# The values of the tile before made directly behind the lower score, in an attention and quantised matmul kernel

**Profile.** How to read it: one execution, slowest core, us unless ns; L and a number is a source line. 1 busy time by engine, 2 the same in 40 slices (tenths; PEclk the granted TensorE clock), 3 DMA queues, 4 the chain that set the end, 5 groups by cost and what they waited for, 6 DMA issues and landing times.

```text
span 428.8 us, 7798 instructions
## 1 busy us (share of the span) xinstructions
PE 395.2 (92%) x2293; PEld 233.8 (55%) x2293; DVE 387.9 (90%) x803; ACT 324.8 (76%) x511; POOL 379.7 (89%) x215
## 2 busy tenths in 40 slices
PE   4568259999999999999999999999999999999996
PEld 3433035566656655555556665556555666666564
DVE  3797999999999999999999999999999998888675
ACT  2455557888788888888888888888788888888650
POOL 2566858899999999999999999999999999999952
PEclk9999587999999999999999999999999999999999
DMA  6902256679898787777778887777765556767642
GB/s 184 325 18 51 69 127 110 178 177 179 195 196 193 145 184 174 173 177 176 179 169 192 196 196 181 149 174 180 178 168 131 125 136 148 148 147 149 147 99 99
DMA packets 165396, 67.76 MB, mean 158 GB/s; under 512 B 131200, under 2 KB 165376, under 8 KB 165376
## 3 DMA queue, kind: packets, MB, share of 16 engines
q1 hardware_dynamic: 165376, 67.52, 67.7%
HBM read 18.22 MB, written 16.78 MB: 82 GB/s over the span
## 4 chain that ended last, share of the span: by engine, by line
PE 81%; DVE 13%; ACT 3%; DMA 1%; issue 1%; POOL 0%; SPq 0%; DVEq 0%; POOLq 0%; ACTq 0%
PE product L448 15%; PE product L450 15%; PE product L449 15%; PE result_bank L489 7%; PE result_bank L467 6%; PE result_bank L466 6%; PE result_bank L468 6%; PE result_bank L460 3%; PE turned L448 3%; PE turned L450 3%; PE turned L449 3%; DVE bn L1003 3%; DVE sums L1064 2%; DMA xs<-in_L_attn_hidden_states 1%; DVE z L1127 1%
## 5 line engine op out<-in xcount | busy, mean ns | idle before, releaser
L448 PE MATMUL product<-z_turned,w_hi 128*128 128x512 f16 x320 | 123.1, 385 | 9.8 <-ACT keys L649 9.0
L449 PE MATMUL product<-z_turned,w_hi 128*128 128x512 f16 x320 | 123.1, 385 | 0.0
L450 PE MATMUL product<-z_turned,w_lo 128*128 128x512 f16 x320 | 122.9, 384 | 0.0
L1064 DVE TENSOR_TENSOR_SCAN sums<-w,zero_bank 128x512 f32<-128x512 f32 x64 | 77.3, 1209 | 0.8 <-ACT w L642 0.8
L1078 DVE TENSOR_TENSOR_SCAN pooled<-keys,zero_bank 128x512 f32<-128x512 f32 x64 | 76.8, 1201 | 0.1
L855 POOL TENSOR_TENSOR keys<-keys,w 128x1024 f32<-128x1024 f32 x32 | 75.7, 2366 | 0.0
L466 PE MATMUL result_bank<-w_hi,d_turned 128*128 128x256 f16 x256 | 70.1, 274 | 0.0
L467 PE MATMUL result_bank<-w_hi,d_turned 128*128 128x256 f16 x256 | 70.0, 273 | 0.0
L468 PE MATMUL result_bank<-w_lo,d_turned 128*128 128x256 f16 x256 | 69.9, 273 | 0.0
L842 POOL TENSOR_TENSOR d_parts<-xd,d_parts 128x1024 f16<-128x1024 f32 x32 | 68.3, 2136 | 1.1 <-ACT d_parts L598 1.1
L675 ACT ACTIVATE z<-xs,z_bias,rs 128x256 f32 (+1 forms) x120 | 67.4, 589 | 2.1 <-DVE z_bias L1051 2.1
(11 more groups left out here) (109 smaller groups left out, 652.9 us busy)
## 6 DMA issues: line engine op xcount, KB each, us to landing
xs<-in_L_attn_hidden_states SPq DMA_DIRECT2D x32, 512.0 KB, 4.6
result<-xs SPq DMA_DIRECT2D x31, 512.0 KB, 4.8
d_turned<-d_parts SPq DMA_TRANSPOSE x32, 4.7
result<-xs SPq DMA_DIRECT2D x2, 256.0 KB, 2.2
z_turned<-z_parts SPq DMA_TRANSPOSE x30, 4.4
wka_nat<-in_L_attn_Wka SPq DMA_DIRECT2D x1, 256.0 KB, 2.9
w_nat<-in_L_attn_Wk SPq DMA_DIRECT2D x1, 256.0 KB, 3.1
w_nat<-in_L_ffn_weight SPq DMA_DIRECT2D x1, 256.0 KB, 6.0
```

The costliest lines, as they stand in the source:

```text
L448: pe.matmul(bank[:], w_hi[m][:, f, rows], turned[:, 0, :, f], start=(f == 0), stop=False)
L449: pe.matmul(bank[:], w_hi[m][:, f, rows], turned[:, 1, :, f], start=False, stop=False)
L450: last = pe.matmul(bank[:], w_lo[m][:, f, rows], turned[:, 0, :, f], start=False, stop=(f == H - 1))
L1064: dve.tensor_tensor_scan(sums[:, k % 2, h], w[:, k % 2, h], zeros, 0.0, ALU.add, ALU.add).then_inc(sum_done, 1)
```

**Old kernel.**

- time, median of 3: 430.51 us (430.33 to 431.11)
- the profiled execution: its own time: 430.57 us
- its span: 428.8 us
- mean granted TensorE clock: 0.978 of full speed
- busy: TensorE matmul: 395.2 us, 92%
- VectorE: 387.9 us, 90%
- GpSimd: 379.7 us, 89%
- ScalarE: 324.8 us, 76%

**Computes.**

```python
xn = layernorm(x)
# attention, with a second layernorm
h = layernorm(xn) * gamma + beta
keys = h @ Wk.T + bk
values = h @ Wv.T + bv
key_att = keys @ Wka.T + bka
w = exp(key_att / sqrt(256))
w = w / cumsum(w, axis=tokens)
attn = cumsum(w * keys, axis=tokens) * values
# feed-forward: x and the weight quantised in blocks of 32 to an fp6 grid
ffn = dequant(quant(xn)) @ dequant(quant(weight)).T + bias
result = x + attn + ffn
```

**Modification.** The two values of tile n-1 move to the front of TensorE's step: the lower one directly behind the lower score, the upper one behind the turn-back, both ahead of the upper score and the keys. The waits follow: the lower key now waits for the upper value of this step to be taken (`val1_done` n), and the upper value for the lower key of the step before to be taken. ScalarE takes the upper value in the middle of its step, behind the lower logarithm and the third normalising, and the upper weight behind the lower share. VectorE has its rows in a new order. No operation is added or left out.

```diff
--- before.py
+++ after.py
@@ -511,7 +511,7 @@
                             else:
                                 pe.wait_ge(s_wlo[VAL], 1)
                         if h == 0 and k > 1:
-                            wait(pe, val1_done, n - 1)
+                            wait(pe, val1_done, n)
                         else:
                             wait(pe, keys_done, 2 * (n - 1) + 1 + h)
                         product(G[2 * h + 1], KEY, h, z_turned[:, k % Z_RING], key_done)
@@ -522,9 +522,10 @@
                             wait(pe, attn0_done, n - 1)
                             if k == 1:
                                 pe.wait_ge(zlo_first, 4)
-                        elif runs(n, 0):
+                        elif k == 1:
                             wait(pe, keys_done, 2 * n + 1)
                         else:
+                            wait(pe, keys_done, 2 * (n - 1) + 1)
                             wait(pe, val1_done, n - 1)
                         product(T if h == 0 else G[1], VAL, h, z_turned[:, (k - 1) % Z_RING], val_done)
 
@@ -572,13 +573,13 @@
                     feed(1)
                 if 2 <= k < B:
                     score(0)
+                    value(0)
                     turn_back(0)
                     turn_back(1)
+                    value(1)
                     score(1)
                     key(0)
                     key(1)
-                    value(0)
-                    value(1)
                     feed(0)
                     feed(1)
                 if k >= B:
@@ -754,16 +755,16 @@
                     weight(0)
                     normalise(0)
                     normalise(1)
+                    log_sum(0)
+                    normalise(2)
+                    take_value()
+                    share(0)
                     weight(1)
-                    log_sum(0)
                     take_keys(0)
-                    share(0)
+                    normalise(3)
+                    log_sum(1)
                     take_keys(1)
-                    log_sum(1)
-                    normalise(2)
                     share(1)
-                    normalise(3)
-                    take_value()
                     guess()
                     z_high()
 
@@ -1217,17 +1218,17 @@
                         refine(s)
                 if 1 < k < B:
                     tile_stats()
+                    sum_weights(0)
                     finish(0)
-                    sum_weights(0)
+                    tile_mean_var()
+                    finish(1)
+                    subtract_log(0)
                     pool_keys(0)
-                    subtract_log(0)
                     sum_weights(1)
-                    finish(1)
-                    tile_mean_var()
                     radicand(0)
+                    attend()
+                    radicand(1)
                     subtract_log(1)
-                    radicand(1)
-                    attend()
                     halve()
                     pool_keys(1)
                     block_max()
```

**Effect.** The kernel now needs 4.1% more time.

The changed kernel takes 448.72 us (median of 4 runs, 446.95 to 449.36) against 430.81 us before; the ratio is 1.0408 with an interval of 1.0371 to 1.0444. The profiled execution took 446.95 us, its span is 445.1 us and its mean granted clock 0.965.

The account below looks back on a forecast made before the run. The prediction took TensorE to bound the kernel at 11.69 us a tile. A loop 0.78 us longer, over 29 tiles, costs 23 us; some 2.5 us for extra small rows brings the forecast to 456 us, range 445 to 464.

Parts of the forecast that it names:

- TensorE is full: TensorE, busy 92.97 of 93 us at full clock, bounds the kernel at 11.69 us a tile, with nothing idle to give.
- The loop: TensorE's lower key waits through ScalarE's upper value, VectorE's lower sum and TensorE's turn-back: 12.47 us against 11.69 a tile.
- A loss of 0.78 us in 29 tiles: TensorE stands still 0.78 us before each lower key, as the loop exceeds its 11.69 us; 23 us over 29 tiles.
- 2.5 us on top: On VectorE, every fourth tile's extra small rows delay its sum, and this goes round the loop: some 2.5 us.
- The milder rival: The loop fits; only VectorE's new wait for its upper weight shows, about 0.3 us a tile: 439 us; no separate chance given.

**Why the time came inside the range though a step was wrong.**

**The main cause.** In the changed kernel VectorE is the pacer, the engine whose own list of rows sets the time of a tile. The new order of rows puts three gaps of 0.29, 0.40 and 0.13 us into its list, which had no slack: four tiles took 46.98 us before and take 50.00 after, so each tile that also makes statistics is about 0.75 us longer. Over 21 such tiles the traces show 15.6 us, of 16.3 by which the spans differ. With the wait for the statistics moved behind the lower sum the kernel took 440.35 us instead of 448.72, with the upper weight put ahead of the lower share 439.92, with both 434.53, against about 430.7 before. TensorE's new order was the same in all three.

**What bounds the kernel before: incomplete.** The prediction said that TensorE is full, 92.97 of 93 us at full clock, with 11.69 us a tile, and that it alone bounds the kernel. It is full, and 11.69 us is its step in three cases of four; with the fourth, 11.90, the mean is 11.75. But VectorE, busy 90.65 of the 93 us, was counted only as a place where delays come from. Its rows follow one another with hardly a gap, wait for no other engine between 150 and 330 us, and also take 11.75 us a tile. So no part of a new gap there was free.

**The loop: the step that failed.** The prediction said that VectorE's lower sum stands behind the lower result addition, which waits for TensorE's turn-back, and so closed a loop of 12.47 us. In the changed list the sum stands ahead of that addition: the diff moves the addition's neighbour, not the addition, and it was misread. VectorE then waits for TensorE nowhere between 150 and 330 us, so the loop isn't closed. Two runs show both sides of this. With the upper value taken ahead of the lower logarithm, which cuts the supposed loop, TensorE's 17.8 us of waiting for the value vanished and came back as 17.7 us of waiting at the turn-back; the time stayed at 448.31 us. With the two VectorE rows put in the order that the prediction had assumed, the loop closed, took 12.55 us a tile where VectorE was otherwise free, and the kernel took 463.22 us. The sum round the loop was good to 0.08 us; it was the sum for another kernel.

**The size: near, for a reason not predicted.** 456 us were predicted, range 445 to 464, and 448.72 measured. A loss of 0.78 us in 29 tiles and 2.5 us on top were forecast, 25.5 us in all; measured were 17.9, from about 0.75 us in the 24 tiles with statistics. That both losses per tile are of like size is luck. A loop through TensorE would have lasted to the end; the traces show the last 91 us unchanged.

**The milder rival was the true mechanism in part.** The prediction's second choice was that the loop fits and only VectorE's new wait for its upper weight shows, at 0.3 us a tile and 439 us. That gap is 0.40 us, and closing it alone gave back 8.8 us, about what the rival had put it at. It did not see the other two: the lower sum's wait for the end of the statistics just ahead of it (0.29), and the difference that follows its logarithm too closely (0.13). The first was to be read in the code: the lower sum carries the wait on the statistics' semaphore, which showed no cost before, while the result addition stood between them.

**How the profile shows it.** TensorE's line says that it waits for ScalarE's upper value, ScalarE's says that it waits for VectorE's lower sum, and VectorE's says that it waits for ScalarE's weight, which comes behind a share that waited 0.53 us for VectorE's own difference, and for itself, never for TensorE. Follow such waits until an engine waits only for what its own rows set going; that one paces. Busy time alone does not name it: in the stretch with statistics TensorE is busy 250.25 of 262.9 us, VectorE 245.94. The Trainium skill's page "Perfetto Trace Analysis" ("Identifying the Most-Contended Engine") takes the occupancy of VectorE as a fair measure of how near it is to its limit, but says that matmul busy time is not a good one for TensorE. This trace agrees with the warning: at the rate of the kernel before, 1476 matmuls in 247.15 us, the 1480 after need 247.8 us and not 250.25, since back-to-back records of 0.38 us overlap (the next starts after 0.22) and separated ones do not. Even 247.8 us is more than VectorE's 245.94, so here only the waits tell which engine paces.

The Trainium skill's page "Perfetto Trace Analysis" ("Optimization Strategy") says to look for the gaps on the engine in question and for what they wait on. This case agrees: closing two such gaps on VectorE gave back 14.2 of 17.9 us.

**What stays open.** With both gaps closed the kernel is still 1.0105 (1.0067 to 1.0143) of the time before, 3.9 us. VectorE's waits there name the upper logarithm (2.3 us, 8 times, between 150 and 330 us), by an estimate 3.7 us in 24 tiles. That this is the rest was not tried. Nor is it shown whether VectorE or TensorE paced the kernel before, as both took 11.75 us a tile.

**What to carry to other kernels.**

Before forecasting a new order of rows, write the new list of each engine out in full and walk every semaphore wait along it; a diff shows which lines moved, not which row ends up ahead of which. Where two engines are within a per cent of each other, cost the order on both: rows of one engine that trade results with another (sum, logarithm, difference, share, weight, sum) need work of their own between them at least as long as the answer takes. Look also for a row that waits for the row directly ahead of it on its own engine: here such a wait cost 0.29 us, and nothing that shows with another row between them.

**What the runs showed of the hardware.**

In these traces a VectorE row that follows without a wait starts before the record of the one ahead has ended: a scan of 1.21 us is followed 1.13 us after its start. A row that waits for the row directly ahead starts later: the lower sum 1.61 us after four statistics instead of 1.32, a loss of 0.29 us in each tile, and 8.4 us of the kernel's time with the wait moved by one row. The profile shows only 0.21 us of it as idle time, since the overlap is lost too; of the 0.40 us that the upper sum loses by waiting for ScalarE's weight it shows 0.33.
